# Eight places for gathered rows, another order of the last sums, and an earlier split of the last second weights

### Which function is being tuned?

```python
def ffn(x, gate_w, gate_b, ew1, eb1, ew2, eb2, sw1, sb1, sw2, sb2):
    gates = softmax(xf @ gate_w + gate_b)
    topv, topi = top_k(gates, 2)
    combine = sum(one_hot(topi, 16) * topv[..., None], axis=1)
    h = gelu(einsum('nd,edh->neh', xf, ew1) + eb1)      # routed, 128 hidden channels each
    eo = einsum('neh,ehd->ned', h, ew2) + eb2
    routed = einsum('ned,ne->nd', eo, combine)
    hs = gelu(einsum('nd,sdh->snh', xf, sw1) + sb1)     # shared, 2 x 2048 hidden channels
    shared = einsum('snh,shd->nd', hs, sw2) + sum(sb2)
    return shared + routed

x = x + recurrence(layernorm(x), ctx)
x = x + ffn(layernorm(x), ...)
```

### What was edited?

The gathered rows `xg` get eight places rather than four: the four new ones (`xg_more`) lie in the rings' memory, so the first gather into them, that of slot tile 4, waits for the down product of chunk `HOLD - 1`. Slot tiles 5 to 10 are gathered two per step, later ones five ahead of the step rather than two. The order in which the quads take their routed rows changes from 2, 0, 1, 3 to 2, 3, 0, 1, and the kept rows of quads 0 and 1, loaded both behind the weight loads of chunk `HOLD + 1`, are loaded one by one behind those of `HOLD + 4` and `HOLD + 6`, with a semaphore each. In the last chunk the split of the second weights is put ahead of its two GELUs on ScalarE, and ahead of the subtraction for `hlo` on VectorE.

```diff
-    TAIL_QUADS = (2, 0, 1, 3)
+    TAIL_QUADS = (2, 3, 0, 1)
+    XGB = 8
...
-        sb("shared_rows", [P, 5 * KC * P], where=routed_mem)
+        xg_more = sb("xg_more", [P, 4, D], where=routed_mem)
+        sb("shared_rows", [P, KC * P], where=routed_mem)
...
+        def gathered(s):
+
+            i = s % XGB
+            return xg[:, i] if i < 4 else xg_more[:, i - 4]
...
-                if c == HOLD + 1:
+                if c in (HOLD + 4, HOLD + 6):
 
                     sp.wait_ge(ry, SLOT_TILES)
-                    for q in range(2):
-                        sp.dma_start(X2[:, q].rearrange("p t d -> p (t d)"), keep_dram[q]).then_inc(keep_in, 16)
-
-            for at, q in enumerate(TAIL_QUADS[:-1]):
+                    q = (c - HOLD - 4) // 2
+                    sp.dma_start(X2[:, q].rearrange("p t d -> p (t d)"), keep_dram[q]).then_inc(keep_in[q], 16)
+
+            for at, q in enumerate(TAIL_QUADS):
+                if q == NQ - 1:
+                    continue
                 sp.wait_ge(comb2s, TB * (at + 1))
...
-                pe.wait_ge(g_in[s % 4], 16 * (s // 4 + 1))
+                pe.wait_ge(g_in[s % XGB], 16 * (s // XGB + 1))
...
+                    last = isinstance(c, int) and c == NCH - 1
+                    if last:
+                        act.wait_ge(down_done, c - 2)
+                        split_w2(c, static)
                     act.wait_ge(b1_ok, 1)
                     act.wait_ge(up_done, c + 1)
...
-                    act.wait_ge(w2_in[slot], 16 * uses(c, static))
-                    nc.scalar.copy(w2hi[:, slot], w2_raw[:, slot]).then_inc(w2_hi, 1)
+                    if not last:
+                        split_w2(c, static)
...
+                    if last:
+                        dve.wait_ge(down_done, c - 2)
+                        split_w2(c, static)
                     dve.wait_ge(h_hi, c + 1)
...
                 if q < 2:
-                    dve.wait_ge(keep_in, 32)
+                    dve.wait_ge(keep_in[q], 16)
...
             def gather(s):
-                need(pool, rT, s - 3)
-                pool.indirect_dma_start(out=xg[:, s % 4], out_offset=None, in_=xn_dram[:, :],
+                need(pool, rT, s - XGB + 1)
+                pool.indirect_dma_start(out=gathered(s), out_offset=None, in_=xn_dram[:, :],
...
                 take_w1(s)
-                if s > 1 and s + 2 < SLOT_TILES:
-                    gather(s + 2)
+                if s == 2:
+                    pool.wait_ge(down_done, HOLD)
+                    gather(4)
+                elif 2 < s < 6:
+                    gather(2 * s - 1)
+                    gather(2 * s)
+                elif s > 5 and s + 5 < SLOT_TILES:
+                    gather(s + 5)
```

More of the change, by code:

```diff
@@ L283, in mixed_layer @@
         scat, tab_in = sem("scat"), sem("tab_in")
-        g_in = [sem(f"g_in{i}") for i in range(4)]
+        g_in = [sem(f"g_in{i}") for i in range(XGB)]
         yg_in = [[sem(f"yg_in{q}{j}") for j in range(2)] for q in range(NQ)]
@@ L289, in mixed_layer @@
         acc_free, tile_ready = sem("acc_free"), sem("tile_ready")
-        keep_out, keep_in = sem("keep_out"), sem("keep_in")
+        keep_out, keep_in = sem("keep_out"), [sem("keep_in0"), sem("keep_in1")]
         rstd1, rstd2 = sem("rstd1"), sem("rstd2")
@@ L616, in routed_T @@
                 i = s % 2
-                pe.wait_ge(g_in[s % 4], 16 * (s // 4 + 1))
+                pe.wait_ge(g_in[s % XGB], 16 * (s // XGB + 1))
                 need(pe, rxc, s - 1)
                 for k in range(KC):
-                    last = nc.tensor.transpose(t_bank[i][:, P * k:P * k + P], xg[:, s % 4, P * k:P * k + P],
+                    last = nc.tensor.transpose(t_bank[i][:, P * k:P * k + P], gathered(s)[:, P * k:P * k + P],
                                                ident[:])
@@ L899, in split_w1, with split_w2 @@
                 nc.scalar.copy(w1hi[:, slot], w1_raw[:, slot]).then_inc(w1_hi, 1)
+            def split_w2(c, static):
+                slot = static % RING
+                act.wait_ge(w2_in[slot], 16 * uses(c, static))
+                nc.scalar.copy(w2hi[:, slot], w2_raw[:, slot]).then_inc(w2_hi, 1)
             class step:
@@ L1140, in f, with split_w2 @@
                 return ap.bitcast(f32)
+            def split_w2(c, static):
+                slot = static % RING
+                dve.wait_ge(w2_hi, c + 1)
+                dve.wait_ge(w2_in[slot], 16 * uses(c, static))
+                V.tensor_tensor(w2lo[:, slot], w2_raw[:, slot], f(w2hi[:, slot]), ALU.subtract).then_inc(w2_lo, 1)
             class step:
@@ L1153, in __new__ @@
                         .then_inc(h_lo, 1)
-                    dve.wait_ge(w2_hi, c + 1)
-                    dve.wait_ge(w2_in[slot], 16 * uses(c, static))
-                    V.tensor_tensor(w2lo[:, slot], w2_raw[:, slot], f(w2hi[:, slot]), ALU.subtract).then_inc(w2_lo, 1)
+                    if not last:
+                        split_w2(c, static)
                     if not isinstance(c, int) or c + 3 < NCH:
@@ L1879, in gather @@
             def gather(s):
-                need(pool, rT, s - 3)
-                pool.indirect_dma_start(out=xg[:, s % 4], out_offset=None, in_=xn_dram[:, :],
+                need(pool, rT, s - XGB + 1)
+                pool.indirect_dma_start(out=gathered(s), out_offset=None, in_=xn_dram[:, :],
                                         in_offset=bass.IndirectOffsetOnAxis(ap=xrow[:, s:s + 1], axis=0))\
-                    .then_inc(g_in[s % 4], 16)
+                    .then_inc(g_in[s % XGB], 16)
             def take_w1(s):
```

### Where does the old version spend its time?

One profiled execution on the slowest core, in us unless ns is written; L12 is line 12 of the kernel. 1 busy time (PEld: TensorE's weight loads), 2 busy tenths in 40 slices (PEclk: granted clock), 3 DMA queues, 4 the chain that ended last, 5 costly groups with the idle time before them and its releaser, 6 DMA issues.

```text
span 878.5 us, 14265 instructions
## 1 busy us (share of the span) xinstructions
PE 842.3 (96%) x4054; PEld 698.5 (80%) x4054; DVE 590.4 (67%) x1245; ACT 464.3 (53%) x824; POOL 182.9 (21%) x223
## 2 busy tenths in 40 slices
PE   2599999999999999999999999999999999999998
PEld 2468888888888888888888888888888888888786
DVE  7977988766577778555777786555676534442873
ACT  7738666353476553454656463445455355554541
POOL 2100000121100000122000001110221677755840
PEclk8599999999999999999999999999999999999999
DMA  8353434388453333574433325665697478878975
GB/s 212 102 170 98 141 104 115 95 149 153 96 156 92 101 96 96 112 187 85 155 108 96 97 72 105 123 139 161 181 196 179 119 238 264 253 218 308 296 247 154
DMA packets 124587, 133.32 MB, mean 152 GB/s; under 512 B 10264, under 2 KB 86608, under 8 KB 124012
## 3 DMA queue, kind: packets, MB, share of 16 engines
q1 hardware_dynamic: 115180, 106.90, 46.3%
q0 software_dynamic: 8784, 25.11, 9.7%
q10 hardware_dynamic: 560, 0.55, 0.2%
HBM read 109.53 MB, written 22.98 MB: 151 GB/s over the span
## 4 chain that ended last, share of the span: by engine, by line
PE 90%; DMA 5%; DVE 3%; issue 1%; POOL 1%; ACT 0%; POOLq 0%; ACTq 0%; DVEq 0%; SPq 0%
PE up L594 13%; PE up L596 13%; PE up L595 13%; PE acc L655 12%; PE acc L660 12%; PE acc L657 12%; PE up L843 4%; DMA xg<-xn_rows,xrow 2%; DMA w_raw<-in_L_ffn_sw 2%; PE up L756 1%; PE misc L620 1%; PE acc L765 1%; PE up L620 1%; PE acc L594 1%; PE acc L596 1%
## 5 line engine op out<-in xcount | busy, mean ns | idle before, releaser
L594 PE MATMUL up<-xs,w1hi 128*128 128x512 f32 (+1 forms) x512 | 200.9, 392 | 0.0
L596 PE MATMUL up<-xs,w1lo 128*128 128x512 f32 (+1 forms) x512 | 197.6, 386 | 0.0
L595 PE MATMUL up<-xs,w1hi 128*128 128x512 f32 (+1 forms) x512 | 197.1, 385 | 0.0
L655 PE MATMUL acc<-w2hi,hhi 128*128 128x512 f32 x494 | 192.9, 390 | 1.9 <-issue 1.4
L657 PE MATMUL acc<-w2lo,hhi 128*128 128x512 f32 x494 | 192.3, 389 | 0.0
L912 ACT ACTIVATE hhi<-up,b_col 128x512 fp32r<-128x512 f32 x128 | 87.2, 681 | 156.4 <-PE up L596 128.4
L1152 DVE TENSOR_TENSOR hlo<-hf,hhi 128x512 fp32r<-128x512 f32 x128 | 86.7, 677 | 87.8 <-ACT hf L915 40.8
L660 PE MATMUL acc<-w2hi,hlo 128*128 128x512 f32 x494 | 132.6, 389 | 0.0
L596 PEld LDWEIGHTS up<-xs,w1lo 128*128 128x128 f32 x512 | 96.2, 188 | 20.0
L595 PEld LDWEIGHTS up<-xs,w1hi 128*128 128x128 f32 x512 | 96.3, 188 | 18.8 <-issue 0.2
L594 PEld LDWEIGHTS up<-xs,w1hi 128*128 128x128 f32 x512 | 96.2, 188 | 18.8 <-issue 0.2
(11 more groups left out here) (268 smaller groups left out, 1022.7 us busy)
## 6 DMA issues: line engine op xcount, KB each, us to landing
w_raw<-in_L_ffn_sw SPq DMA_DIRECT2D x266, 256.0 KB, 3.1
expert_rows<-ysb SPq DMA_DIRECT2D x47, 256.0 KB
xn_rows<-kn POOLq DMA_DIRECT2D x16, 256.0 KB, 8.8
e2raw<-in_L_ffn_ew SPq DMA_DIRECT2D x16, 256.0 KB, 5.0
ew_sb<-in_L_ffn_ew SPq DMA_DIRECT2D x16, 256.0 KB, 6.7
X<-in_x SPq DMA_DIRECT2D x12, 256.0 KB, 9.8
vin<-in_ctx SPq DMA_DIRECT2D x12, 256.0 KB, 10.8
out<-X SPq DMA_DIRECT2D x12, 256.0 KB, 4.0
```

The source lines that it names most:

```text
L594: nc.tensor.matmul(o, lhs[0], rhs[0], start=start, stop=False)
L595: nc.tensor.matmul(o, lhs[0], rhs[1], start=False, stop=False)
L596: return nc.tensor.matmul(o, lhs[1], rhs[0], start=False, stop=stop)
L655: nc.tensor.matmul(acc[t][:], hh, w2hi[:, slot], start=first and (q > 0 or t >= HT) or again, stop=False)
```

### How long did it take before?

| what | value |
|---|---|
| median of three runs (lowest to highest) | 875.45 us (874.45 to 880.27) |
| the profiled execution's own time | 880.29 us |
| its span in the profile | 878.5 us |
| TensorE busy, span | 842.3 us, 96% |
| TensorE busy, 700 to 720 us | 17.92 of 20 us |
| TensorE busy, 740 to 760 us | 20.00 of 20 us |
| TensorE busy, 790 to 820 us | 28.33 of 30 us |
| TensorE busy, 850 to 879 us | 24.54 of 29 us |
| DMA engines' busy share, 790 to 820 us | 0.91 |
| granted TensorE clock from 640 us on | 1.00 |

### What was predicted before the run?

The prediction took TensorE to bound the kernel where the change acts; its terms, 1.6 + 1.0 + 1.0 + 0.5 = 4.1 us, were taken as 3.3 us, giving 872.1 us with a range of 868.5 to 876.0.

### Did it help?

The edit hardly moved the run time (-0.34%).

| | kernel before | kernel after |
|---|---|---|
| median of 20 runs (lowest to highest), us | 877.71 (874.21 to 882.12) | 873.63 (872.26 to 877.58) |
| the profiled execution's own time, us | 880.29 | 873.43 |
| its span in the profile, us | 878.5 | 871.8 |

The ratio is 0.9966, 95% interval 0.9952 to 0.9981: 3.0 us of 877.71 (1.7 to 4.2), small and clear of noise. The medians lie 4.08 us apart, and the times of after lie closer together.

What follows compares the result with a forecast made beforehand.

Steps and rivals of the forecast that it cites:

- That the change could win 0.7% at most: From 690 us on, TensorE's five recorded waits, about 6.1 us or 0.7% of the time, were all there was to win.
- The later waits for gathered rows: At the routed tiles, TensorE's later waits, about 1.6 us, should go with gathers five tiles ahead rather than two.
- The first such wait, 2.1 us, of which only half was counted: Near the start of the routed tiles, TensorE's first wait for gathered rows, 2.1 us, was counted as a 1.0 us gain.
- The waits laid to the kept rows, 1.9 us, of which about 1 was counted: At the down product, waits of 1.4 and 0.5 us; spreading the kept rows' loads should give back about 1 us.
- The last split, 0.5 us: In the last chunk, TensorE's wait for the last low weights, 0.5 us, should go whole.
- The discount from 4.1 to 3.3 us: Over the whole sum, 4.1 us was taken as 3.3, as some waits may be smaller in an ordinary execution.
- The way to 877 us: Gathers hold up GpSimd's expert weight copies, the last quad's store collides with the final tiles' stores; about 877 us.

### Why was the prediction right, and where a step was off?

The forecast was 3.3 us less than 875.45 us, thus 872.1 us in a range of 868.5 to 876.0; the measured median is 873.63 us, and the ratio of 0.9966 (0.9952 to 0.9981) stands for 3.0 us.

**The main cause.** TensorE lost time in two places near the end, in some executions and not in others, and the change takes both away. The gathers of routed rows were issued only 5.7 us ahead of their use in a steady stretch and needed up to 7.3 us to land. With the four profiles in which they were issued so, the routed stretch, from just ahead of chunk `HOLD - 1` to the last routed tile, took 103.11, 102.13, 99.72 and 102.14 us, 101.8 on the mean; with the three in which they were issued as the change does it, 99.42, 99.35 and 99.52, 99.4 on the mean. That is 2.3 us. The kept rows of two quads, 2 MB loaded in one go just as the gathers of expert rows began, held up these gathers and the weight loads. VectorE adds the gathered rows ahead of the subtraction for the next low weights, so where the first sums began 17.3 us or more behind the last routed tile's down product, TensorE stood 1.4 to 1.7 us for these low weights; where they began at 15.7 us or earlier, it didn't. With the kept rows later they began at 13.8 to 14.5 us. With them early, the shared stretch, from the routed tiles to the last sum, was 2.1 to 2.6 us longer than with them later (78.92 us, or 78.47 with the last split) in three of five profiles, of which the recorded waits of TensorE make 1.7 to 2.1 us, and less than 0.1 us longer in two, 1.4 us on the mean; in the three with them later it never was. The last split adds 0.45 us: 78.92 us without it and 78.47 with it, both with the kept rows later. The sum, 2.3 + 1.4 + 0.45 = 4.2 us, is a mean over few executions; the medians lie 4.08 us apart, and it stands at the upper end of the 1.7 to 4.2 us of the ratio's interval. Two other kernels measured less than these stretches say. With the earlier gathers and the later kept rows, 3.7 us by the stretches, the kernel took 874.93 us, a gain of 0.9 us (-0.6 to 2.5); with four places and gathers three tiles ahead, at least 2.3 us by the stretches, it took 875.26 us, no gain (-1.6 to 1.3), both beside 875.88 us for the kernel before. So where the time went is seen in the traces, and how much of it an ordinary execution loses is not settled.

**That the change could win 0.7% at most,** the five recorded waits of TensorE from 690 us on, since TensorE is the limit: this held for the time. A sixth wait of 0.3 us, at the last routed tile, was not counted, and it stayed (0.2 us after). TensorE is 96% busy before and after, and what was to be had were the gaps. The Trainium skill says in "Perfetto Trace Analysis", Identifying the Most-Contended Engine, that TensorE's busy share is a poor measure of distance from the limit; this case agrees, as the share reads 96% in both profiles, 6.7 us of span apart.

**The later waits for gathered rows** (1.6 us forecast to go): gone in all four kernels with an earlier issue.

**The first such wait, 2.1 us, of which only half was counted** because gathers come two per step there and the one of slot tile 4 waits for a down product. This term was mis-sized against the profile it was read from: no wait for gathered rows was left, and the routed stretch fell by 3.69 us, not 2.6. The doubt had a grain of truth. One tile at the start took 2.6 us (transposes at 705.50 and 708.10 us) rather than 2.03, and the kernel with four places and a lead of three, which has neither pair nor added wait, ran the stretch in 98.73 us, 0.7 less. Against the mean of the four profiles with the old gathers (2.3 us), 2.6 was about the size.

**The waits laid to the kept rows, 1.9 us, of which about 1 was counted** since the bytes stay in a crowded stretch. The cause was right: with the kept rows later alone (875.25 us) no weight load was late and the waits were gone. The path was wrong: the forecast laid them to a weight load that took 17.77 us to land, and that one stood behind neither. The wait of 1.36 us ended with the low part of second weights that VectorE made at 814.32 to 815.01 us, behind sums of gathered rows that it could begin only at 811.06; the high part had been ready since 811.09. The wait of 0.54 us ended on the next such low part, behind four more sums, and there a weight load that landed late had a part: VectorE had stood 1.69 us for its high copy. The size was too small for an execution that suffers (2.1 to 2.6 us) and nearer for the mean (1.4 us), for the wrong reason: no residue of contention stays, but two of five executions had no loss to begin with. DMA engines at 0.92 busy from 792 to 820 us in the kernel after cost TensorE nothing: the gathered rows were there by 803.68 us, and ScalarE waited for no weights. The Trainium skill, in "DMA: Bandwidth & Descriptors", Queues, rings and completion order, says that SyncE has one row of rings of its own, that each DMA engine consumes the descriptors of a ring in order, and that it takes turns between the rows. The trace agrees with it: the weight loads were issued on SyncE's row behind 2 MB of kept rows, and one took 17.8 us to land where the median was 3.8. Which of the two did it, the place in the row or the gathers beside it, no run here told apart.

**The order of the quads** had no term in the sum. It brought nothing: alone the kernel took 877.41 us against 876.91, and with the gathers and the kept rows changed but the old order kept, the shared stretch was 78.92 us, 0.45 us over that of the whole change, which is the worth of the last split.

**The last split, 0.5 us**: measured 0.45 and 0.47 us in the traces.

**The discount from 4.1 to 3.3 us** because the profiled execution stood 4.8 us above the median: the reason was sound, as that execution had both losses at nearly their full size. The size of the discount had no row behind it, and that the forecast of 3.3 us lies so near to 3.0 is in part luck: one term was too large for the mean of the traces and another too small. But the absolute forecast leaned on a median of three runs, 875.45 us, and over 20 runs the kernel before took 877.71; this, not the gain, is why the measured time is 1.5 us above the forecast.

**The way to 877 us**, by copies of expert weights held up in the burst of gathers and by the last quad's store meeting the final tiles' stores: it did not come. TensorE waits for no copy of expert weights in the kernel after, and the last addition to the end of the span takes 878.5 - 875.09 = 3.4 us before and 871.8 - 868.38 = 3.4 us after.

**What stays open.** No single part is clear of noise in the times; their sizes rest on stretches of one execution for each kernel. Why the two kernels named above measured less than their stretches say wasn't found. Why gathers at a lead of two came in time in one execution (0.2 us of waits) and not in three others wasn't found.

### What carries over to other kernels?

Compare the time from a prefetch's issue to its use with the longest landing, not the median: here 5.7 us against 7.3 us at most and 5.1 in the middle, and one step more of lead (7.2 us) took the waits out of the trace without a single new buffer, though the median showed no gain. A large load that is needed late should not be issued just ahead of transfers that are needed soon: here weight loads behind it and gathers from another engine both came later. When an engine waits, follow what ended last through the engine that made it, in the order of its program: the late weight load caught the eye, and most of the wait came from sums that VectorE did first. When a tuned kernel's times spread by some us, look for waits that come in some executions only, and take several profiles before a wait is priced from one.

### What did the runs show of the hardware that was not expected?

One issue of a 256 KB load by SyncE took 3.26 to 5.94 us in all five profiles with the kept rows loaded in one go, always the fifth weight load behind them, and at most 0.51 us in the three without. What the sequencer waited for isn't in the records. The load held up is that of the second weights of chunk `HOLD + 4`, and TensorE's waits are at `HOLD + 2` and `HOLD + 3`, so the long issue goes with the losses below and doesn't make them. The Trainium skill, "DMA: Bandwidth & Descriptors", Issuing engines are not separate DMA queues, calls the time to start a DMA usually small beside the DMA itself; that held for the median issue (0.33 us of 3.8), and not behind 2 MB of outstanding loads. TensorE lost time where that issue took 5.54 us or more (2.1 to 2.6 us) and none where it took 3.99 us or less.
